# All id rows spread before the picks, and each tile's layers issued before the next tile's last group is turned

## The edit

Three things. (1) `spread_ids` 6 and 7 stand before the first picks; the five dummy matmuls before the dense transposes are gone; the transposes of the dense features stand behind the second unit of picks; the second unit of tables is loaded before the dense features; `hi(1)` of ScalarE stands behind the first ScalarE mask, and VectorE's two memsets behind unit 3 instead of unit 1. (2) Tile 1's groups 2 to 4 are turned between the parts of tile 0's products, and tile 0's layers stand between the parts of tile 1's products. (3) From tile 1 on, all four parts of a tile's products are issued in a row, then all three layers of that tile with the turns of the next tile's groups between them; the next tile's last group (2 tables) is turned behind layer 3. The arithmetic is the same.

```diff
--- before.py
+++ after.py
@@ -22,7 +22,6 @@
 MASKS = 5
 RING = 6
 WARM = 4
-WARM_AGAIN = 5
 
 
 def pair_layout(nf):
@@ -201,8 +200,9 @@
                         sp.dma_start(table[a:b, u % RAW, i], src[a:b, c:c + HALF]).then_inc(table_in[u % RAW], 16)
 
             load_unit(0)
+            load_unit(1)
             sp.dma_start(dense_sb[:], dense.rearrange("(t p) d -> p t d", p=P)).then_inc(dense_in, 16)
-            for u in range(1, UNITS):
+            for u in range(2, UNITS):
                 load_unit(u)
             sp.dma_start(wd_parts, w1_dense.rearrange("a p n -> p a n")).then_inc(wd_in, 16)
             sp.dma_start(w1_sb[:], w1_pairs.rearrange("(c p) n -> p c n", p=P)).then_inc(w1_in, 16)
@@ -317,7 +317,7 @@
                 table_rest(u)
                 for c in range(first, end):
                     mask(k, c)
-                if u == 1:
+                if u == 3:
                     dve.memset(xt[:].rearrange("p t s j f -> p (t s j) f")[:, :, NF:Q], 0.0)
                     dve.memset(gram[:], 1.0).then_inc(pads_ready, 1)
             dve.wait_ge(wd_in, 16)
@@ -408,21 +408,21 @@
             keep_ids(2)
             keep_ids(3)
             hi(0)
-            hi(1)
             keep_ids(4)
             keep_ids(6)
             act.wait_ge(row_no_ready, 2)
             last_mask(0)
-
-            act.wait_ge(transposed, 1)
-            act.copy(dense_t[:], ps_t[:, 0])
-            for t in range(TILES):
-                last = act.copy(xt[:, t, :, :, 0].rearrange("p s j -> p j s"),
-                                ps_t[:, 0, t].rearrange("p (j s) -> p j s", j=NQ))
-            last.then_inc(xt_ready, 1)
+            hi(1)
             for u in range(UNITS):
                 if u + 2 < UNITS:
                     hi(u + 2)
+                if u == 0:
+                    act.wait_ge(transposed, 1)
+                    act.copy(dense_t[:], ps_t[:, 0])
+                    for t in range(TILES):
+                        last = act.copy(xt[:, t, :, :, 0].rearrange("p s j -> p j s"),
+                                        ps_t[:, 0, t].rearrange("p (j s) -> p j s", j=NQ))
+                    last.then_inc(xt_ready, 1)
                 if u % 2:
                     if u + 1 < UNITS:
                         last_mask(u // 2 + 1)
@@ -430,29 +430,37 @@
                 if u in TURN_AFTER:
                     to_xt(*divmod(TURN_AFTER[u], NG))
             act.wait_ge(small_in, 32)
-            for t in range(TILES):
-                last_tile = t == TILES - 1
-                done = EARLY if t == 0 else 0
-                spread_part(t, 0)
-                if t:
-                    relu1(t - 1)
-                spread_part(t, 1)
-                if t and not last_tile:
-                    relu2(t - 1)
-                spread_part(t, 2)
-                if not last_tile and done < 1:
+
+            spread_part(0, 0)
+            to_xt(1, 2)
+            spread_part(0, 1)
+            to_xt(1, 3)
+            spread_part(0, 2)
+            to_xt(1, 4)
+            spread_part(0, 3)
+            spread_part(1, 0)
+            spread_part(1, 1)
+            relu1(0)
+            spread_part(1, 2)
+            to_xt(2, 0)
+            spread_part(1, 3)
+            relu2(0)
+            to_xt(2, 1)
+            keep_y(0)
+            for t in range(1, TILES - 1):
+                if t > 1:
+                    for part in range(PARTS):
+                        spread_part(t, part)
                     to_xt(t + 1, 0)
-                spread_part(t, 3)
-                if last_tile:
-                    relu2(t - 1)
-                    keep_y(t - 1)
-                else:
-                    for g in range(max(done, 1), 3):
-                        to_xt(t + 1, g)
-                    if t:
-                        keep_y(t - 1)
-                    for g in range(3, NG):
-                        to_xt(t + 1, g)
+                    to_xt(t + 1, 1)
+                to_xt(t + 1, 2)
+                relu1(t)
+                to_xt(t + 1, 3)
+                relu2(t)
+                keep_y(t)
+                to_xt(t + 1, 4)
+            for part in range(PARTS):
+                spread_part(TILES - 1, part)
             act.wait_ge(h1_done, TILES)
             act.activation(h1[:, (TILES - 1) % 2, 0:N1 // 2].rearrange("p k b -> p (k b)"),
                            ps_g[:, 0, 0, 0:N1 // 2 * P], ACT.Relu).then_inc(h1_ready, 1)
@@ -481,12 +489,9 @@
             spread_ids(4)
             pe.wait_ge(pick_ids_dve, 1)
             spread_ids(5)
-            for i in range(WARM_AGAIN):
-                pe.matmul(ps_g[:, 0, 0, 0:P], ident[:], ident[:], start=True, stop=True)
-            pe.wait_ge(dense_in, 16)
-            for t in range(TILES):
-                last = pe.transpose(ps_t[:, 0, t], dense_sb[:, t], ident[:])
-            last.then_inc(transposed, 1)
+            pe.wait_ge(pick_ids_act, 3)
+            spread_ids(6)
+            spread_ids(7)
 
             def pick_first():
 
@@ -626,41 +631,53 @@
             for u in range(UNITS):
                 if u == 0:
                     pick_first()
-                    pe.wait_ge(pick_ids_act, 3)
-                    spread_ids(6)
-                    spread_ids(7)
                 else:
                     pick(u)
+                if u == 1:
+                    pe.wait_ge(dense_in, 16)
+                    for t in range(TILES):
+                        last = pe.transpose(ps_t[:, 0, t], dense_sb[:, t], ident[:])
+                    last.then_inc(transposed, 1)
                 if u in TURN_AFTER:
                     t, g = divmod(TURN_AFTER[u], NG)
                     turn(t, g, g + 1)
+
             products(0, 0)
-            for t in range(TILES):
-                last_tile = t == TILES - 1
-                done = EARLY if t == 0 else 0
-                if t:
-
-                    layer1(t - 1, 2, PC + 1)
-                products(t, 1)
-                if t and not last_tile:
-                    layer2(t - 1)
-                products(t, 2)
-                if not last_tile:
-                    turn(t + 1, done, 1)
-                products(t, 3)
-                if last_tile:
-
-                    layer2(t - 1)
+            turn(1, 2, 3)
+            products(0, 1)
+            turn(1, 3, 4)
+            products(0, 2)
+            turn(1, 4, 5)
+            products(0, 3)
+            products(1, 0)
+            layer1(0, 0, 2)
+            products(1, 1)
+            layer1(0, 2, PC + 1)
+            products(1, 2)
+            turn(2, 0, 1)
+            layer2(0)
+            products(1, 3)
+            turn(2, 1, 2)
+            layer3(0)
+            for t in range(1, TILES - 1):
+                if t > 1:
+                    for part in range(PARTS):
+                        products(t, part)
+                    turn(t + 1, 0, 1)
+                    layer1(t, 0, 1)
+                    turn(t + 1, 1, 2)
+                    layer1(t, 1, 2)
+                else:
                     layer1(t, 0, 2)
-                    layer3(t - 1)
-                else:
-                    turn(t + 1, max(done, 1), 3)
-                    if t:
-                        layer3(t - 1)
-                    layer1(t, 0, 1)
-                    turn(t + 1, 3, NG)
-                    layer1(t, 1, 2)
-                    products(t + 1, 0)
+                turn(t + 1, 2, 3)
+                layer1(t, 2, PC + 1)
+                turn(t + 1, 3, 4)
+                layer2(t)
+                layer3(t)
+                turn(t + 1, 4, NG)
+            for part in range(PARTS):
+                products(TILES - 1, part)
+            layer1(TILES - 1, 0, 2)
             t = TILES - 1
             layer1(t, 2, PC + 1)
             layer2(t)
```

## What the kernel has to compute

```python
e = jnp.stack([tbl_0[ids[:, 0]], ..., tbl_25[ids[:, 25]]], axis=1)      # 512 x 26 x 128
combined = jnp.concatenate([dense[:, None, :], e], axis=1)              # 512 x 27 x 128
interactions = jnp.einsum('bfd,bgd->bfg', combined, combined)
iu0, iu1 = np.triu_indices(27, k=1)
z = jnp.concatenate([dense, interactions[:, iu0, iu1]], axis=1)
h = jnp.concatenate([z, dense], axis=1)                                 # 512 x 607
h = jnp.maximum(h @ W_top1 + b_top1, 0.0)                               # 512
h = jnp.maximum(h @ W_top2 + b_top2, 0.0)                               # 256
y = h @ W_top3                                                          # 1
```

## The kernel as it stood

| | before |
|---|---|
| profiled execution, time | 126.69 us |
| its span | 124.9 us |
| TensorE matmul busy | 107.3 us (86%) |
| VectorE busy | 66.0 us (53%) |
| ScalarE busy | 81.5 us (65%) |
| GpSimd busy | 74.5 us (60%) |
| indirect gathers, L238 | 72, mean 1015 ns |
| share of the chain that ended last: GpSimd's gathers | 58% |
| mean granted TensorE clock | 0.986 |

### Its profile

The page is one execution under the profiler, slowest core; times in us unless marked ns, Lnnn a source line. Parts: engine busy times, 40 slices in busy tenths (PEclk is TensorE's granted clock), DMA queues, the critical chain, the costliest instruction groups (busy, mean ns, idle before and its releaser), DMA issues.

```text
span 124.9 us, 2147 instructions
## 1 busy us (share of the span) xinstructions
PE 107.3 (86%) x726; PEld 93.9 (75%) x726; DVE 66.0 (53%) x206; ACT 81.5 (65%) x232; POOL 74.5 (60%) x81
## 2 busy tenths in 40 slices
PE   5999659799999998893899995899986399898693
PEld 5698347588888887793899993799984299897591
DVE  1493389999969930698033675042583005693011
ACT  4534498789798935999634779944789627684020
POOL 2787878978787777777777777777777300001000
PEclk9999976999999999999999999999999999999999
DMA  1899844168993121212221212221212200000000
GB/s 46 237 277 305 225 135 131 70 167 192 349 383 104 50 58 42 66 47 63 57 65 42 68 42 63 57 65 47 66 42 66 58 5 0 0 0 7 15 0 1
DMA packets 7417, 11.58 MB, mean 93 GB/s; under 512 B 2293, under 2 KB 3477, under 8 KB 7406
## 3 DMA queue, kind: packets, MB, share of 16 engines
q1 hardware_dynamic: 5070, 6.72, 18.2%
q0 software_dynamic: 2336, 4.73, 13.8%
HBM read 11.23 MB, written 0.00 MB: 90 GB/s over the span
## 4 chain that ended last, share of the span: by engine, by line
POOL 58%; issue 18%; PE 10%; DMA 5%; DVE 5%; SPq 1%; ACT 0%
POOL rows L238 58%; DVE gram L266 4%; PE ps L592 3%; PE ps_g L563 3%; PE ps_g L592 2%; DMA rows<-tbl,ids_sb 2%; PE ps_g L609 2%; DMA gram<-side 2%; DMA ids_sb<-ids 1%; SPq L183 1%; DVE side L268 1%; PE ps_t L541 0%; SPq L188 0%; PE ps L622 0%; DVE h L339 0%
## 5 line engine op out<-in xcount | busy, mean ns | idle before, releaser
L238 POOL DMA_INDIRECT rows<-tbl,ids_sb x72 | 73.1, 1015 | 23.2 <-issue 21.3
L266 DVE COPY gram<-ps_g 26x32 f32<-26x32 f32 x128 | 23.4, 182 | 37.6 <-PE ps_g L563 35.4
L563 PE MATMUL ps_g<-xt 128*122 128x108 f32 x256 | 30.0, 272 | 1.9 <-ACT side L268 0.6
L266 ACT COPY gram<-ps_g 26x32 f32<-26x32 f32 x128 | 22.7, 178 | 13.0 <-PE ps_g L563 11.2
L563 PEld LDWEIGHTS ps_g<-xt 128*122 128x122 f32 x256 | 28.4, 187 | 3.0 <-DVE side L268 1.6
L526 PE MATMUL ps_g<-masks,table_hi 125*128 125x512 f32 x56 | 23.4, 418 | 3.6 <-DVE masks L287 3.6
L528 PE MATMUL ps_g<-masks,table_lo 125*128 125x512 f32 x56 | 22.8, 407 | 0.0
L382 ACT COPY xt<-ps_t 128x512 f32<-128x512 f32 (+1 forms) x20 | 18.9, 985 | 3.9 <-PE ps_t L541 3.8
L287 DVE TENSOR_SCALAR masks<-pick_ids,row_no 125x1024 fp32r<-125x1024 f32 x28 | 19.7, 756 | 0.1
L526 PEld LDWEIGHTS ps_g<-masks,table_hi 125*128 125x128 f32 x56 | 11.1, 198 | 6.4 <-issue 4.2
L541 PE MATMUL ps_t<-ident,rows 128*128 128x128 f32 x72 | 11.2, 275 | 3.5 <-DMA rows<-tbl,ids_sb 1.8
(11 more groups left out here) (54 smaller groups left out, 84.8 us busy)
## 6 DMA issues: line engine op xcount, KB each, us to landing
table<-tbl SPq DMA_DIRECT2D x16, 224.0 KB
rows<-tbl,ids_sb POOLq DMA_INDIRECT x72, 2.6
w_sb<-w_pairs SPq DMA_DIRECT2D x1, 1024.0 KB, 8.6
h<-w_dense SPq DMA_DIRECT2D x1, 512.0 KB, 5.4
w_sb<-w SPq DMA_DIRECT2D x1, 512.0 KB, 8.9
table<-tbl SPq DMA_DIRECT2D x16, 26.0 KB
dense_sb<-dense SPq DMA_DIRECT2D x1, 256.0 KB, 4.1
gram<-side SPq DMA_DIRECT2D x12, 15.0 KB
```

The source lines that it names most:

```text
L238: pool.indirect_dma_start(out=rows[:, step % RING, f - a, :], out_offset=None, in_=tables[f], in_offset=bass.IndirectOffsetOnAxis(ap=ids_s ...
L266: copy(gram[Q * q:Q * q + NF - 1, t % 2, :, s0:s0 + PART].rearrange("p c (k s) -> p c k s", s=GB), block_j[0:NF - 1, G0 + q::NQ])
L563: last = pe.matmul(ps_g[0:MG, part % 2, i // GB, c:c + NQ * NF], xt[:, t, s].rearrange("p j f -> p (j f)")[:, 0:MG], xt[:, t, s, :, 0:NF], ...
```

## Timing with the edit

Change in run time: +5.8%.

The changed kernel is slower: 1.0584 times the time of before (95% interval 1.0551 to 1.0617), that is 134.2 us beside 126.7 us on average (three executions of 133.97 to 134.47 us, four of 126.66 to 126.98). Two more executions of the changed kernel took 136.17 and 136.79 us and are not in the ratio; the profiled one (136.79 us, span 134.8 us) is among them, and a fall of TensorE's clock makes its last stage 2.2 us too long for the comparison.

The account below looks back on a forecast made before the run. The series of each tile's products, copies, side move and layers bounds the kernel, not gathers: tile 3's products at 105.3, plus 10.2 and 11.4, a span of 126.9, plus 1.8: 128.7 us, range 126.9 to 130.9.

Parts of the forecast that it names:

- The gathers leave the critical path: Tile 2's loop: to stay bound by gathers it must start by 80 us; the forecast said it starts later.
- The period of 20.9 us: Tile 2's loop in series: products 1.8, copies 8.4, side move 3.5, layer 1 2.7, layer 2 1.8, small steps about 2.7 us.
- Tile 2's products at 84.4 us: Start of tile 2's products, forecast from tile 0's copies ending near 59 us plus 12.2, 2.1, 1.2 and 9.8 us.
- tile 0's copies ending near 59 us: Tile 0's products, blocked by turns of tile 1's groups 3 and 4, whose rows land near 52 and 55 us.
- Early picks gain 4 us: Early stage: the 2.67 us wait at 17.10 shrinks, so tile 0's products begin some 4 us earlier.
- The tail: From tile 3's first products at 105.3 us to the end: 10.2 us for products and copies, 11.4 for what follows.
- The other side, 125.2 us: Early stage gains enough or the series overlaps more, so gathers still set the last tile: 125.2 us; faster had chance 0.08.

## Review

### Why the prediction was wrong

The direction and the cause were right; the time, 128.7 us with 130.9 as its upper bound, was 5.5 us too low. Of this, 3.9 us lie in the forecast start of tile 2's products and 1.64 us in the forecast period from there to tile 3's.

**Main cause, shown.** The kernel became 5.8% slower because each tile's work was put in series: its products with their copies, the side move, three layers with their relus, and the next tile's last turn. From tile 2's first products to tile 3's this takes 22.54 us, where before 19.95 us sufficed and the gathers set the end; from tile 1's to tile 2's it takes 29.49 us instead of 18.36. With this series put alone into the kernel before, the time was 7.7% above it (136.1 to 136.3 us); with it alone undone, the kernel took 127.4 to 130.9 us in four executions, beside 133.97 us in the changed kernel's fastest. Before, the layers of one tile ran on TensorE while VectorE and ScalarE copied the next tile's products; in series TensorE waits six times in tile 2's period and gathered rows lie unused.

**The gathers leave the critical path: right.** The forecast said so, from a series of 20.9 us. GpSimd's share of the chain that ended last fell from 58% to 0%.

**The period of 20.9 us: mis-sized, it measured 22.54.** The copies were nearly right (10.36 us from the first products to the end of the copies, forecast 10.2). The side move was taken from the last tile, where GpSimd issues one of four DMAs, as 3.5 us; for the other tiles SyncE issues all four in turn and it takes 102.80 - 98.66 = 4.14 us. The layers were priced from the start of one group of matmuls to the start of the next, which holds as long as TensorE goes straight on. In series the relu waits for the last matmul's end: layer 1 took 2.98 us to its relu (forecast 2.7), layer 2 took 2.09 (forecast 1.8). The rest of the 1.64 us lies in the small steps: relus, layer 3, turn and copy took 2.97 us from 105.78 to 106.43 and from 108.52 to 110.84, not 2.7.

**Tile 2's products at 84.4 us: the step that missed most, they started at 88.30.** The forecast had TensorE held up by the turns of tile 1's groups 3 and 4 and tile 0's copies ending near 59 us. TensorE did wait for those rows, 0.67 us at 52.70 and 1.17 us at 56.22, but the chain of waits does not go through it: it goes through ScalarE, which from 47.25 us on copied tile 0's parts and, between them, tile 1's groups without a gap. The three copies of tile 1's groups, 2.63 us, are what the change put into that queue, and tile 0's copies ended at 60.8 us. From there the forecast took 12.2 us of TensorE, 2.1 of copies, 1.2 for tile 0's relu and layer 3, and 9.8 for tile 1's layers, 25.3 in all; 27.5 were measured. The 12.2 became 12.93 (60.80 to 73.73), with a wait of 0.53 us for tile 0's side move in it, and the copies 2.09. The last two terms, 11.0 us, became 12.48 (75.82 to 88.30): the forecast names no side move in this stretch, but the chain goes through one of 4.44 us, beside which tile 0's relu and layer 3 are done, and then through layer 1 (2.98), its relu (0.65), layer 2 (2.09) and 2.32 for the second relu, layer 3, turn and copy.

**Early picks gain 4 us: wrong, 0.9.** The 2.67 us wait at 17 us went, as forecast, but 2.54 us of waiting for masks came ahead of 29.66 us, followed by picks at a granted clock of 0.57 from 30 to 34 us. The two memsets had been moved there, in VectorE's queue ahead of those masks. In four other executions with the same early stage the gain was 1.2 to 1.6 us. With the memsets put back the picks gained 1.3 us more than in the changed kernel, and the time did not change clearly (ratio 1.0566 beside 1.0584). That the turns of tile 1 between tile 0's parts would cut such a gain off was wrong: with the memsets back it is still 1.32 us at tile 1's products and 0.83 us at tile 3's.

**The tail: right.** 10.36 us from tile 3's first products to its copied gram, forecast 10.2; then 13.6 us to the end, of which the fall of the clock took 2.2, forecast 11.4.

**The other side, 125.2 us: ruled out.** It needed the stages to overlap; the chain of waits shows no overlap in tile 2's period. With the last turn moved ahead of layer 2, that period became 1.11 us shorter, just the turn with its wait and copy, and the kernel took 131.9 to 133.3 us.

### What to carry to other kernels

Work placed between two stages may look like a delay of the second and yet be what fills the wait of the first. Before taking it out of the last tile, add up the period with it in series for every tile, with the end of each producer and not its start-to-start pace, and compare that with the period of the engine that sets the end.

Price the queue of every engine that the moved work passes through. A turn placed between two parts brings its copy into the queue of the engine that empties the parts, and here that engine, not TensorE with its visible waits, set the pace.

A stage priced at the last tile need not cost the same in the others. And a gain ahead of a queue that paces the kernel turns into idle time, which can cost TensorE its clock just when the late data arrive.

### What the runs showed of the hardware

**The clock as a further price of waiting.** With the early stage of the change alone, TensorE was busy 0.40 us between 95 and 98 us and 1.14 between 98 and 101, and was then granted 0.53, mostly the 1.2 GHz level, for the following 3 us, where before it stayed at 1.00: there its busy time from 95.1 to 101 us was 3.12 us. The first layer group took 1.91 us instead of 1.06. The page "TensorE: Matmul & The Clock Gate" of the Trainium skill says, in its section on the HAM clock gate, that the throttled state is the default and activity releases it; the trace agrees in that the clock fell behind this little work and was 1.00 again from 104 to 106 us, behind 3 us of steady work. In the changed kernel's profiled execution the same happened in the tail, after a wait of 2.23 us and another of 1.00: the granted clock was 0.58 and 0.57 in the two stretches between 122 and 130 us, and 24 matmuls took 5.17 us where they take 2.94 at 1.00, the 2.4 GHz level. The mean granted clock differs between executions of one kernel (0.961 to 0.987 for the changed one), so one trace is not enough to price the fall.

**A gather beside a subtraction of VectorE.** The gather issued just behind the start of VectorE's memset of `gram` took near three times as long, wherever the memset was; behind that memset comes the subtraction that makes the low table part. In the changed kernel (VectorE and GpSimd by timeline):

```profile
26.86 0.91 DVE L322 MEMSET gram<- 128x1024 f32 x1 [0.16 <-PE ps_g L533]
27.70 1.16 DVE L294 TENSOR_TENSOR table_lo<-table,table_hi 125x1024 fp32r<-125x1024 f32 x1
...
34.66 1.21 DVE L294 TENSOR_TENSOR table_lo<-table,table_hi 125x1024 fp32r<-125x1024 f32 x1
```

```profile
25.74 0.94 POOL L238 DMA_INDIRECT rows<-tbl,ids_sb  x1 [0.30 <-issue]
26.98 2.69 POOL L238 DMA_INDIRECT rows<-tbl,ids_sb  x1 [0.30 <-issue]
...
35.20 1.49 POOL L238 DMA_INDIRECT rows<-tbl,ids_sb  x1 [0.30 <-issue]
```

Before, the memset at 21.16 us met a gather of 2.73 us at 21.23; with the memsets back behind unit 1 it was 2.67 us at 17.47, beside the memset at 17.34. The page "SBUF — State Buffer" of the Trainium skill describes, in its warning on VectorE blocking DMA, that GpSimd can't write descriptors while a VectorE operation of the two-port kind holds the port they share. The rows agree that work of VectorE delays a gather, but they show neither the port nor the kind.

They do point at the subtraction. The gather at 35.20 us has no memset near it, starts within a subtraction and takes 1.49 us; it ends 36.69 - 35.87 = 0.82 us behind that subtraction. The long gather at 26.98 us ends 29.67 - 28.86 = 0.81 us behind the next subtraction. Before, the gather of 2.73 us ends 0.82 us behind one (23.96 and 23.14), and with the memsets back the one of 2.67 us 0.80 us (20.14 and 19.34). The longer memset of `xt` (24.51 to 26.70 us) left the gather at 25.74 us its 0.94. Not every gather beside a subtraction is held: the one at 20.67 us, begun 0.08 us ahead of the subtraction at 20.75, took 0.94 us. Why the gather at 26.98 us, begun 0.72 us ahead of its subtraction and within the memset of `gram`, waited for it was not tried, so a share of that memset stays possible.
